# Local attention of a recurrent block in tiles of 64 array rows, with a new order of the work

## The chip, the cores and the metric

The kernel runs on the eight cores of one Trainium2 chip. Each core computes one of eight sequences and needs nothing of the others. The time is that of the slowest core, in device microseconds.

## The reference

The input is x (8, 512, 128). After a layer norm, two branches start from xn: a causal global attention with 16 heads of 8, and a stack of six layers. Each layer is a local attention with 16 heads of 64 over windows of 32 tokens and a feed-forward block. Their results are combined as x + s * silu(ffn).

```python
def local_attention(q, k, v):
    bq = q.reshape(b, h, nw, w, d)
    ...
    bk2, bv2 = (look(bk), look(bv))
    sim = jnp.einsum('bhwie,bhwje->bhwij', bq, bk2) * QK_SCALE
    sim = jnp.where(mask, -jnp.finfo(sim.dtype).max, sim)
    attn = jax.nn.softmax(sim, -1)
    out = jnp.einsum('bhwij,bhwje->bhwie', attn, bv2)
...
for i in range(DEPTH):
    x = attn_layer(shift_tokens(x), Wqkv[i], q_scale[i], k_scale[i], Wo[i]) + x
    x = ffn_layer(shift_tokens(x), ln_g[i], ln_b[i], W1[i], b1[i], W2[i], b2[i]) + x
...
x = x + s * g
```

`look` puts the 32 keys of the window before in front of a window's own, so each query sees 64 keys. Queries and keys are normalised to unit length, scaled and turned by rotary tables. `shift_tokens` moves half of the channels by one token, so a token tile needs its own and the tile before it from the layer below. All matmuls are fp32, but for the masks.

## The kernel before

The first 107 us or so are layer norm, global attention and its output (lines 259 to 377 and their like on the other engines). The rest is 24 **jobs**: job n is token tile t = n % 4 (128 tokens) of layer l = n // 4. The parts of a job are, with the engine and line that do most of it:

- `proj` 0 to 5: TensorE multiplies the tile by 512 columns of Wqkv each (L723) into one of the two banks of `pj`. For q and k, ScalarE squares (L394) and VectorE multiplies by the two rotary tables into `rots` (L534); for v, ScalarE copies (L390).
- `squares`, `norms`: VectorE sums the squares (L542) and finds 1/sqrt in twelve small steps (L550 to L565). GpSimd adds the two rotary halves (`add`, L301) and multiplies by the norms (`scale`, L309).
- `turn` 0 to 3: TensorE transposes q and k into bank `tq` (L731), ScalarE copies them out. Two heads (a pair) lie one above the other in the 128 partitions. For q, two copies of 64 partitions each (L408) leave zeros between the heads, so that a pair and a window make a block diagonal stationary operand of 128 rows and 64 columns. `tail` (GpSimd, L316) puts the last 32 keys of the tile before in front.
- `score` 0 and 1: a unit is two of the four windows. TensorE writes the mask into bank `sc` with one bf16 matmul (L740) and adds 16 matmuls of 128x64 by 64 columns (L746). VectorE takes the maximum (L577) and subtracts it (L581), ScalarE takes the exponential (L414), VectorE sums and inverts (`sum`, L586 and L590), GpSimd multiplies (L321).
- `turnp`, `pv`: p is transposed into bank `tp` (L756), copied out in two halves with zeros between them (L422), and 16 matmuls with 64 columns of v as stationary operand and 64 columns of p moving write bank `ob` (L770), which ScalarE copies to `oT` (L429). Unit 0's windows need the values shifted by 32 tokens: `vs`, which SyncE copies by DMA (`shift`, L236 and L238).
- `wo`, `mean`, `var`, `rstd`, `wide`, `up`, `down`: the output projection (L777), the residual (L597), a layer norm through matmuls (L785, L790, L793; GpSimd's power at L294; VectorE's `wide`, L603 and L606, writes the normalised xn), the feed-forward block (L803, gelu at L446, L614, L811) and the residual (L624), whose count `x_ffn` the first projection of job n + 4 waits for.

Each engine works through its own list of parts, in program order, with semaphore waits in between. The list is made ahead by `plan`: a part of kind `kind` with time `at` in the table `TIMES` stands, for job n, at PERIOD * n + at, and each engine's parts of all jobs are sorted by that. The numbers do nothing else. They decide which jobs' parts stand side by side on an engine, and four jobs are in flight at a time. SyncE's list has the shift, and after the last tile of a layer two loads into the buffers that this layer has left: the attention weights of layer l + 2 once `wo` has read them, and the feed-forward weights.

```python
elif kind == "wo" and t == TT - 1 and l + 2 < DEPTH:

    sp.wait_ge(y_ready, n + 1)
    sp.dma_start(wattn[:, l % 2, :], wattn_dram[128 * (l + 2):128 * (l + 3), :]).then_inc(wattn_in[l % 2], 16)
```

GpSimd's list has `tables` once a layer (`ltable`, L270): the rotary tables of a layer with its scales in them. Ahead of everything GpSimd clears a few buffers (L256, L259), qT and pT among them for their zeros. VectorE's layer norm at the start begins at L483; L484 is its second step.

## Time and profile before

| | |
|---|---|
| time, median of 3 runs | 600.84 us (600.78 to 601.37) |
| the profiled execution | 600.67 us |
| its span on the slowest core (5) | 598.9 us; the eight cores 589.6 to 598.9 |
| busy on core 5: TensorE, VectorE, ScalarE, GpSimd | 538.8, 486.9, 409.0, 357.3 us |
| matmul records and as many weight loads | 5644 |

The span reaches from the first to the last instruction of a core; the time adds 1.8 us around it. A matmul in fp32 stands as two matmul records and two weight loads (PEld), and a record's end is modelled, so a record lasts longer than the distance to the next start. L12 is line 12 of the kernel.

### The profile page before, as it was taken

How to read it: one execution, taken by the hardware profiler on the slowest of the kernel's cores; microseconds unless marked ns; L12 is line 12 of the kernel's file. 1: busy time of each engine (PE TensorE's matmuls, PEld its weight loads, DVE VectorE, ACT ScalarE, POOL GpSimd, SP SyncE). 2: the span in 40 equal slices, each digit the busy share in tenths (PEclk: the TensorE clock that was granted, in tenths of full speed). 3: DMA queues.
4: the chain of work that ended last, by engine and by line, in shares of the span. 5: the costliest groups of instructions: out<-in, count | busy, mean ns of one | idle time of the engine just before them, and what ended most of it. 6: DMA issues, size and time to landing. Idle time of an engine off the chain costs nothing.

```text
span 598.9 us, 15659 instructions; the slowest of 8 cores (589.6 to 598.9 us)
## 1 busy us (share of the span) xinstructions
PE 538.8 (90%) x5644; PEld 384.2 (64%) x5644; DVE 486.9 (81%) x1088; ACT 409.0 (68%) x815; POOL 357.3 (60%) x364
## 2 busy tenths in 40 slices
PE   0789999688999989999899999999999999999864
PEld 0456655235677657776577766776777767777753
DVE  7477878557899997999979999799998999999533
ACT  1575544246668867788767887588777887778742
POOL 7156656267856676656766667556757567566410
PEclk9899999978999999999999999899999999999978
DMA  8200000401100053010521105021041311101100
GB/s 232 90 2 2 1 2 1 150 26 37 37 14 25 2 177 96 16 36 2 176 73 37 38 2 177 25 87 36 2 174 28 85 37 30 37 7 31 37 2 19
DMA packets 7292, 31.23 MB, mean 52 GB/s; under 512 B 1136, under 2 KB 2544, under 8 KB 6448
## 3 DMA queue, kind: packets, MB, share of 16 engines
q1 hardware_dynamic: 7216, 30.22, 16.8%
q8 instruction: 47, 0.77, 0.5%
q14 instruction: 29, 0.24, 0.1%
HBM read 18.16 MB, written 0.26 MB: 31 GB/s over the span
## 4 chain that ended last, share of the span: by engine, by line
POOL 37%; issue 28%; DVE 19%; PE 14%; ACT 2%; DMA 0%; POOLq 0%; DVEq 0%; ACTq 0%
POOL rots L309 16%; POOL rots L301 10%; POOL p L321 6%; DVE n L542 4%; DVE rots L534 4%; PE sc L665 3%; PE fb L665 3%; POOL rstd L294 2%; DVE rtmp L560 2%; DVE rtmp L563 2%; DVE rn L565 2%; POOL ltable L270 2%; PE pj L723 1%; POOL kT L316 1%; PE tq L673 1%
## 5 line engine op out<-in xcount | busy, mean ns | idle before, releaser
L309 POOL TENSOR_TENSOR rots<-rots,rn 128x512 f32<-128x512 f32 x96 | 99.0, 1043 | 97.1 <-DVE rn L565 97.1
L723 PE MATMUL pj<-wattn,x 128*128 128x512 f32 x288 | 152.5, 632 | 3.9 <-DVE rots L534 3.7
L301 POOL TENSOR_TENSOR rots<-rots 128x512 f32<-128x512 f32 x96 | 121.3, 1275 | 24.3 <-DVE rots L534 24.3
L534 DVE TENSOR_TENSOR rots<-pj,ltable 128x1024 f32<-128x1024 f32 x96 | 116.9, 1219 | 21.2 <-ACT sq L394 19.7
L723 PEld LDWEIGHTS pj<-wattn,x 128*128 128x128 f32 x288 | 46.4, 194 | 40.8 <-issue 37.0
L278 POOL TENSOR_TENSOR p<-p,rinv 128x128 f32<-128x128 f32 (+3 forms) x64 | 46.1, 722 | 42.6 <-DVE rinv L509 41.8
L408 ACT COPY qT<-tq 64x512 f32<-64x512 f32 x96 | 55.6, 580 | 19.5 <-PE tq L731 19.0
L770 PEld LDWEIGHTS ob<-pT,vbuf 128*64 128x64 f32 x1536 | 49.6, 139 | 28.9 <-issue 24.2
L394 ACT ACTIVATE sq<-pj 128x512 f32<-128x512 f32 x96 | 57.9, 603 | 12.6 <-PE pj L723 11.8
L731 PE MATMUL tq<-ident,rots 128*128 128x128 f32 x384 | 59.9, 279 | 6.6 <-POOL rots L309 6.3
L321 POOL TENSOR_TENSOR p<-p,rinv 128x512 f32<-128x512 f32 x48 | 50.1, 1043 | 24.3 <-DVE rinv L590 24.3
L770 PE MATMUL ob<-pT,vbuf 128*64 128x64 f32 x1536 | 56.1, 227 | 7.5 <-DMA vbuf<-vbuf 7.5
L422 ACT COPY pT<-tp 64x512 f32<-64x512 f32 x96 | 55.2, 575 | 4.3 <-PE tp L756 3.7
L746 PEld LDWEIGHTS sc<-kT,qT 128*64 128x64 f32 x1536 | 49.4, 139 | 13.5 <-issue 13.5
L542 DVE TENSOR_REDUCE n<-sq 128x16 f32<-128x1024 f32 x48 | 57.9, 1206 | 0.0
L746 PE MATMUL sc<-kT,qT 128*64 128x64 f32 x1536 | 56.1, 227 | 0.0
L731 PEld LDWEIGHTS tq<-ident,rots 128*128 128x128 f32 x384 | 44.3, 142 | 12.4 <-POOL rots L309 7.3
L777 PE MATMUL tp<-oT,wattn 128*128 128x128 f32 x384 | 49.2, 281 | 0.9 <-ACT oT L429 0.9
L390 ACT COPY vbuf<-pj 128x512 f32<-128x512 f32 x48 | 28.3, 589 | 30.5 <-PE pj L723 30.5
L414 ACT ACTIVATE p<-p 128x512 f32<-128x512 f32 x48 | 30.1, 627 | 27.0 <-DVE p L581 27.0
L777 PEld LDWEIGHTS tp<-oT,wattn 128*128 128x128 f32 x384 | 44.7, 191 | 2.6 <-ACT oT L429 1.0
L577 DVE TENSOR_REDUCE nmax<-sc 128x8 f32<-128x512 f32 x48 | 33.0, 687 | 11.8 <-PE sc L746 11.8
(120 smaller groups left out, 984.4 us busy)
## 6 DMA issues: line engine op xcount, KB each, us to landing
wattn<-in_wattn SPq DMA_DIRECT2D x6, 2176.0 KB, 10.9
vbuf<-vbuf SPq DMA_DIRECT2D x24, 384.0 KB, 4.2
wffn<-in_wffn SPq DMA_DIRECT2D x6, 537.5 KB, 4.6
vbuf<-vbuf SPq DMA_DIRECT2D x18, 128.0 KB, 4.0
table<-in_table SPq DMA_DIRECT2D x1, 512.0 KB, 12.9
xtok<-in_x SPq DMA_DIRECT2D x1, 256.0 KB, 2.8
sq<-in_wo SPq DMA_DIRECT2D x1, 256.0 KB, 4.5
out<-rots SPq DMA_DIRECT2D x2, 128.0 KB, 1.9
```

Source lines behind the costliest of these rows:

```text
L301: nc.gpsimd.tensor_tensor(own, own, other, ALU.add).then_inc(added, 1)
L309: nc.gpsimd.tensor_tensor(r3, r3, rn[:, n % 2, at:at + H // 2].unsqueeze(2).broadcast_to([128, H // 2, DH]), ALU.mult).then_inc(normed, 1)
L321: nc.gpsimd.tensor_tensor(p3, p3, rinv[:, U % F_RING, :].unsqueeze(2).broadcast_to([128, 8, 2 * W]), ALU.mult).then_inc(pn_ready, 1)
L394: nc.scalar.activation(sq[:, qkv, 512 * a:512 * a + 512], pj[:, a, :], ACT.Square).then_inc(sq_ready, 1)
L408: done = nc.scalar.copy(qT[rows, t, half, :, r, :], src[rows, :, :].rearrange("p i (w q) -> p i w q", q=W))
L534: nc.vector.tensor_tensor(rots[:, qk::2, part].rearrange("p k (h d) -> p k h d", d=DH), src.unsqueeze(1).broadcast_to([128, 2, H // 2, DH] ...
L542: nc.vector.reduce_sum(n2[:, H * i:H * i + H], sq[:, i, :].rearrange("p (h d) -> p h d", d=DH), AX.X).then_inc(n2_ready, 1)
L723: mm(pj[:, i % 2, :], x[:, 128 * t:128 * t + 128], wattn[:, l % 2, 512 * i:512 * i + 512], start=True, stop=True).then_inc(proj_ready, 1)
L731: done = tr(tq[:, 0, 128 * i4:128 * i4 + 128], rot[:, qk, at:at + 128], ident[:, :])
L746: done = mm(sc[rows:rows + 64, 0, at:at + 2 * W], qT[:, t, pair, win, :, :], kT[:, t, pair, W * win:W * win + 2 * W], start=False, stop=(w ...
L770: done = mm(ob[rows:rows + 64, 0, at:at + 2 * W], values[:, t, DH * h:DH * h + DH], pT[:, U % 2, h, :, :], start=True, stop=True)
L777: done = mm(tp[:, 0, 0:128], wattn[:, l % 2, at:at + D], oT[:, n % 2, pair, :, :, :].rearrange("p a b c -> p (a b c)"), start=(pair == 0), ...
```

## The change

Scores and values are computed in smaller tiles of the array. A score matmul takes one head and one window, 64 rows by 32 columns, with the head's 64 keys moving; heads of odd and even number use the two halves of the rows, and pairs the four column groups, so eight tiles stand beside each other. The mask is written by eight bf16 matmuls of the same tile shape. A values matmul takes one window's 64 keys: 64 rows, 64 columns of v, and 32 columns of p moving; the two windows of a unit use the two row halves, the two heads of a pair the two column halves. There are 32 matmuls in place of 16 in each.

The two row halves write two different banks. `so` has two banks, and each holds scores in its first half and values in its second, in place of `sc` and `ob`. So TensorE waits, ahead of scores, until ScalarE has copied the values out, and ahead of values until VectorE has read the scores; the two counters `scored` and `valued` name which. q and p have no zeros between them any more: their two copies become one each (before L408 and L422), and the clearing of qT and pT goes. VectorE's maximum and its subtraction read the two banks through one access pattern of as many elements. The table of order is new for every engine; PERIOD is the same.

```diff
--- before.py
+++ after.py
@@ -31,34 +31,34 @@
 PERIOD = 18.48
 TIMES = {
     "sync": [
-        ("shift", 0, 62.26), ("wo", 0, 73.42), ("down", 0, 91.06),
+        ("shift", 0, 81.14), ("wo", 0, 103.05), ("down", 0, 152.01),
     ],
...
@@ -133,7 +133,7 @@
         rstd = sb("rstd", [128, 1])
         half_neg = sb("half_neg", [128, 1])
 
-        qT = sb("qT", [128, TT, PAIRS, 128 // W, 2, W])
+        qT = sb("qT", [128, TT, PAIRS, 128])
         kT = sb("kT", [128, TT, PAIRS, W + 128])
         vbuf = sb("vbuf", [128, 8, INNER])
         v, vs = vbuf[:, 0:4, :], vbuf[:, 4:8, :]
@@ -143,7 +143,7 @@
         psums = sb("psums", [128, F_RING, 8])
         rinv = sb("rinv", [128, F_RING, 8])
 
-        pT = sb("pT", [128, 2, H, 2, W])
+        pT = sb("pT", [128, 2, 4, 4, W])
         oT = sb("oT", [128, 2, PAIRS, 2, 2, W])
 
         xc = sb("xc", [128, 128])
@@ -171,8 +171,9 @@
         xtn, xtc, xtq = (rots[:, i, 0:S].rearrange("p (t c) -> p t c", t=TT) for i in range(3))
 
         pj, fb = ps("pj", 2), ps("fb", 2)
-        sc, tp, ob, tq = (ps(name, 1) for name in ("sc", "tp", "ob", "tq"))
-        sc1, tp1, ob1 = [sc[:, 0, :], fb[:, 0, :]], [tp[:, 0, :], tq[:, 0, :]], [ob[:, 0, :], fb[:, 1, :]]
+        so, tp, tq = ps("so", 2), ps("tp", 1), ps("tq", 1)
+        sc, ob = so[:, :, 0:256], so[:, :, 256:512]
+        sc1, tp1, ob1 = [so[:, 0, :], fb[:, 0, :]], [tp[:, 0, :], tq[:, 0, :]], [so[:, 1, :], fb[:, 1, :]]
 
         const_in, x_loaded, table_loaded = sem("const_in"), sem("x_loaded"), sem("table_loaded")
         wattn_in = [sem("wattn_in0"), sem("wattn_in1")]
@@ -203,7 +204,7 @@
         g_ready, gated, out_turned, res_ready = sem("g_ready"), sem("gated"), sem("out_turned"), sem("res_ready")
 
         block = ctx.enter_context(nc.Block())
-        NZERO = 6
+        NZERO = 4
 
 
         head_mask = lambda u: bo[:, 1 + u // 4 + 4 * (u % 4):2 + u // 4 + 4 * (u % 4)]
@@ -254,8 +255,7 @@
         def _(pool):
 
             nc.gpsimd.memset(v1, 0.0).then_inc(f_v_zeroed, 1)
-            for a, value in ((mean_w[:, :], 1.0 / D), (half_neg[:, :], -0.5), (kT[:, 0, :, 0:W], 0.0), (qT[:, :, :, :, :, :], 0.0),
-                             (pT[:, :, :, :, :], 0.0)):
+            for a, value in ((mean_w[:, :], 1.0 / D), (half_neg[:, :], -0.5), (kT[:, 0, :, 0:W], 0.0)):
                 nc.gpsimd.memset(a, value).then_inc(zero_ready, 1)
             pool.wait_ge(const_in, NCONST)
             pool.wait_ge(zero_ready, 1)
@@ -400,14 +400,8 @@
                     act.wait_ge(turned, 4 * n + i + 1)
                     src = tq[:, 0, :].rearrange("p (i c) -> p i c", c=128)
                     half = slice(4 * a, 4 * a + 4)
-                    if qk:
-                        done = nc.scalar.copy(kT[:, t, half, W:W + 128], src)
-                    else:
-                        for r in range(2):
-                            rows = slice(64 * r, 64 * r + 64)
-                            done = nc.scalar.copy(qT[rows, t, half, :, r, :],
-                                                  src[rows, :, :].rearrange("p i (w q) -> p i w q", q=W))
-                    done.then_inc(turn_out, 1)
+                    dst = kT[:, t, half, W:W + 128] if qk else qT[:, t, half, :]
+                    nc.scalar.copy(dst, src).then_inc(turn_out, 1)
                 elif kind == "score":
                     U = UNITS * n + i
                     act.wait_ge(shifted_ready, U + 1)
@@ -417,17 +411,12 @@
                     act.wait_ge(tp_ready, U + 1)
 
                     act.wait_ge(pv_ready, past(U - 1))
-                    for r in range(2):
-                        rows = slice(64 * r, 64 * r + 64)
-                        done = nc.scalar.copy(pT[rows, U % 2, :, r, :],
-                                              tp[rows, 0, :].rearrange("p (h q) -> p h q", q=W))
-                    done.then_inc(pt_ready, 1)
+                    nc.scalar.copy(pT[:, U % 2, :, :, :].rearrange("p b c q -> p (b c q)"), tp[:, 0, :]).then_inc(pt_ready, 1)
                 elif kind == "pv":
                     act.wait_ge(pv_ready, UNITS * n + i + 1)
 
                     act.wait_ge(y_ready, past(n - 1))
-                    nc.scalar.copy(oT[:, n % 2, :, :, i, :], ob[:, 0, :].rearrange("p (i w q) -> p i w q", i=PAIRS, q=W)
-                                   ).then_inc(o_ready, 1)
+                    nc.scalar.copy(oT[:, n % 2, :, :, i, :], ob.rearrange("p w (i q) -> p i w q", q=W)).then_inc(o_ready, 1)
                 elif kind == "mean":
                     act.wait_ge(mean_ready, n + 1)
 
@@ -571,14 +560,15 @@
                     nc.vector.tensor_scalar(var[:, :], fb[:, 0, 128:129], EPS, None, ALU.add).then_inc(var_copied, 1)
                 elif kind == "score":
                     U = UNITS * n + i
-                    s3 = sc[:, 0, :].rearrange("p (i k) -> p i k", i=8)
-                    p3 = p[:, U % F_RING, :].rearrange("p (i k) -> p i k", i=8)
+                    s4 = sc.rearrange("p b (i k) -> p b i k", k=2 * W)
+                    p4 = p[:, U % F_RING, :].rearrange("p (b i k) -> p b i k", b=2, k=2 * W)
+                    most = nmax[:, U % F_RING, :].rearrange("p (b i) -> p b i", b=2)
                     dve.wait_ge(sc_ready, U + 1)
-                    nc.vector.reduce_max(nmax[:, U % F_RING, :], s3, AX.X, negate=True).then_inc(mx_ready, 1)
+                    nc.vector.reduce_max(most, s4, AX.X, negate=True).then_inc(mx_ready, 1)
 
                     dve.wait_ge(tp_ready, past(U - F_RING + 1))
                     dve.wait_ge(mx_ready, U + 1)
-                    nc.vector.tensor_tensor(p3, s3, nmax[:, U % F_RING, :].unsqueeze(2).broadcast_to([128, 8, 2 * W]),
+                    nc.vector.tensor_tensor(p4, s4, most.unsqueeze(3).broadcast_to([128, 2, 4, 2 * W]),
                                             ALU.add).then_inc(shifted_ready, 1)
                 elif kind == "sum":
                     U = UNITS * n + i
@@ -704,6 +694,7 @@
 
             pe.wait_ge(zero_ready, NZERO)
             pe.wait_ge(edge_ready, 2)
+            scored, valued = 0, 0
             for kind, n, i in plan("pe"):
                 l, t = n // TT, n % TT
                 if kind == "proj":
@@ -733,19 +724,26 @@
                 elif kind == "score":
 
                     pe.wait_ge(shifted_ready, UNITS * n + i)
+
+                    pe.wait_ge(o_ready, valued)
                     pe.wait_ge(turn_out, 4 * n + 4)
                     if t:
                         pe.wait_ge(tail_ready, (TT - 1) * l + t)
                     first = 0 if t == 0 and i == 0 else 1
-                    mm(sc[:, 0, :], ident_b[:, :],
-                       lmask[:, first:first + 2, :].unsqueeze(1).broadcast_to([128, 4, 2, 2 * W]), start=True, stop=False)
-                    for w in range(2):
-                        win = i + 2 * w
-                        for pair in range(PAIRS):
-                            rows, at = 64 * (pair % 2), 2 * W * (pair // 2 * 2 + w)
-                            done = mm(sc[rows:rows + 64, 0, at:at + 2 * W], qT[:, t, pair, win, :, :],
-                                      kT[:, t, pair, W * win:W * win + 2 * W], start=False, stop=(w == 1 and pair >= PAIRS - 2))
+                    tiles = [(r, c) for c in range(4) for r in range(2)]
+                    for r, c in tiles:
+                        half = slice(64 * r, 64 * r + 64)
+                        mm(sc[32 * c:32 * c + 32, r, :], ident_b[half, 64 * r:64 * r + 32],
+                           lmask[half, first:first + 2, :].unsqueeze(1).broadcast_to([64, 2, 2, 2 * W]), start=True, stop=False)
+                    for g in range(2):
+                        for w in range(2):
+                            win, at = i + 2 * w, 2 * W * (2 * g + w)
+                            for r, c in tiles:
+                                half, pair = slice(64 * r, 64 * r + 64), 4 * g + c
+                                done = mm(sc[32 * c:32 * c + 32, r, at:at + 2 * W], qT[half, t, pair, W * win:W * win + W],
+                                          kT[half, t, pair, W * win:W * win + 2 * W], start=False, stop=(g == 1 and w == 1))
                     done.then_inc(sc_ready, 1)
+                    scored += 1
                 elif kind == "turnp":
                     U = UNITS * n + i
                     pe.wait_ge(pn_ready, U + 1)
@@ -759,17 +757,22 @@
                     U = UNITS * n + i
                     pe.wait_ge(pt_ready, U + 1)
                     pe.wait_ge(o_ready, U)
+
+                    pe.wait_ge(shifted_ready, scored)
                     if i == 0:
                         pe.wait_ge(vs_in[t], (32 if t else 16) * (l + 1))
                         pe.wait_ge(layers_zero, 1)
                     else:
                         pe.wait_ge(v_ready, 2 * n + 2)
                     values = v if i else vs
-                    for h in range(H):
-                        rows, at = 64 * (h % 2), 2 * W * (h // 2)
-                        done = mm(ob[rows:rows + 64, 0, at:at + 2 * W], values[:, t, DH * h:DH * h + DH],
-                                  pT[:, U % 2, h, :, :], start=True, stop=True)
+                    for pair in range(PAIRS):
+                        for r in range(2):
+                            for w in range(2):
+                                h, half = 2 * pair + r, slice(64 * w, 64 * w + 64)
+                                done = mm(ob[64 * r:64 * r + 64, w, W * pair:W * pair + W], values[half, t, DH * h:DH * h + DH],
+                                          pT[half, U % 2, 2 * r + pair // 4, pair % 4, :], start=True, stop=True)
                     done.then_inc(pv_ready, 1)
+                    valued += 1
                 elif kind == "wo":
                     pe.wait_ge(o_ready, UNITS * (n + 1))
                     for pair in range(PAIRS):
```

TensorE, in the layers: from the turn of p to `down`, before (L756 turn of p, L770 values, L731 turn, L803 up, L723 projection, L740 and L746 scores, L777 output projection, L811 down):

```order
L756 MATMUL tp<-ident,p 128x128 x4
L770 MATMUL ob<-pT,vbuf 64x64 x16
L731 MATMUL tq<-ident,rots 128x128 x4
L803 MATMUL fb<-xn,wffn 114x128 x2
L803 MATMUL fb<-xn,wffn 113x128 x2
L803 MATMUL fb<-xn,wffn 114x128 x2
L723 MATMUL pj<-wattn,x 128x512
L770 MATMUL ob<-pT,vbuf 64x64 x16
L740 MATMUL sc<-mask,ident_b 128x512
L746 MATMUL sc<-kT,qT 64x64 x16
L777 MATMUL tp<-oT,wattn 128x128 x8
L811 MATMUL fb<-ffbuf,wffn 128x128 x3
```

and in the change (L754 turn of p, L796 the spread of rstd, L722 turn, L772 values, L806 up, L736 and L743 scores, L780 output projection, L714 projection, L814 down):

```order
L754 MATMUL tp<-ident,p 128x128 x4
L796 MATMUL fb<-ident,rstd 128x128
L722 MATMUL tq<-ident,rots 128x128 x4
L772 MATMUL so<-pT,vbuf 64x32 x32
L806 MATMUL fb<-xn,wffn 114x128 x2
L806 MATMUL fb<-xn,wffn 113x128 x2
L806 MATMUL fb<-xn,wffn 114x128 x2
L736 MATMUL so<-mask,ident_b 32x256 x8
L743 MATMUL so<-kT,qT 32x64 x32
L780 MATMUL tp<-oT,wattn 128x128 x8
L714 MATMUL pj<-wattn,x 128x512
L814 MATMUL fb<-ffbuf,wffn 128x128 x3
```

The up projection now stands between a unit's values and the next scores, where a projection and the second values stood.

VectorE, from `var` to the norms, before (L571 var, L534 rotary product, L542 sum of squares, L603 and L606 `wide`, L550 first step of the norms):

```order
L571 TENSOR_SCALAR var<-fb 128x1
L534 TENSOR_TENSOR rots<-pj,ltable 128x2x512
L542 TENSOR_REDUCE n<-sq 128x16
L603 TENSOR_TENSOR diag<-xc,fb 128x128
L606 TENSOR_SCALAR xn<-diag,wffn 128x128
L534 TENSOR_TENSOR rots<-pj,ltable 128x2x512
L542 TENSOR_REDUCE n<-sq 128x16
L550 TENSOR_SCALAR n<-n 128x32
```

and in the change (L560 var, L523 product, L576 and L580 the second sum of p and its inverse, L531 sum of squares, L593 and L596 `wide`, L539 norms):

```order
L560 TENSOR_SCALAR var<-fb 128x1
L523 TENSOR_TENSOR rots<-pj,ltable 128x2x512
L576 TENSOR_REDUCE psums<-p 128x8
L580 RECIPROCAL rinv<-psums 128x8
L523 TENSOR_TENSOR rots<-pj,ltable 128x2x512
L531 TENSOR_REDUCE n<-sq 128x16
L523 TENSOR_TENSOR rots<-pj,ltable 128x2x512
L531 TENSOR_REDUCE n<-sq 128x16
L593 TENSOR_TENSOR diag<-xc,fb 128x128
L596 TENSOR_SCALAR xn<-diag,wffn 128x128
L539 TENSOR_SCALAR n<-n 128x32
```

`wide` has moved behind the second sum of squares, next to the norms, and a whole round of products lies between it and `var`.

SyncE's queue around the end of the first layer, before (L236 and L238 the shift of job 3, L242 the weights of layer 2, L236 the shift of job 4, L245 the feed-forward weights):

```order
L236 DMA vbuf<-vbuf 96x1024
L238 DMA vbuf<-vbuf 32x1024
L242 DMA wattn<-in_wattn 128x4352
L236 DMA vbuf<-vbuf 96x1024
L245 DMA wffn<-in_wffn 128x1075
```

and in the change (L237 and L239 the shift of job 3, L237 that of job 4, L243 the weights, L237 and L239 the shift of job 5):

```order
L237 DMA vbuf<-vbuf 96x1024
L239 DMA vbuf<-vbuf 32x1024
L237 DMA vbuf<-vbuf 96x1024
L243 DMA wattn<-in_wattn 128x4352
L237 DMA vbuf<-vbuf 96x1024
L239 DMA vbuf<-vbuf 32x1024
```

The shift of the next layer's first job has moved ahead of the weights.

## Rows read from the trace of the kernel before

**Rows 1.** The page, chain that ended last: shares of the span by engine.

```profile
POOL 37%; issue 28%; DVE 19%; PE 14%; ACT 2%; DMA 0%; POOLq 0%; DVEq 0%; ACTq 0%
```

**Rows 2.** Timeline, TensorE, two output projections: start us, length us, records.

```profile
342.47 2.05 PE L777 MATMUL tp<-oT,wattn 128*128 128x128 f32 x16
...
360.90 2.05 PE L777 MATMUL tp<-oT,wattn 128*128 128x128 f32 x16
```

**Rows 3.** Windows and groups, one pitch: busy (count) PE, PEld, DVE, ACT, POOL; clock.

```profile
339.50:357.93 18.43, 18.25 (x208) 13.48 (x206) 17.02 (x36) 14.83 (x28) 11.63 (x11) 1.00 0.01 2
...
L534 DVE TENSOR_TENSOR rots<-pj,ltable 128x1024 f32<-128x1024 f32 x4 | 4.9, 1218 | 0.4 <-ACT sq L394 0.3
...
L577 DVE TENSOR_REDUCE nmax<-sc 128x8 f32<-128x512 f32 x2 | 1.4, 684 | 0.2 <-PE sc L746 0.2
...
L790 PE MATMUL fb<-mean_w,xc 128*128 128x1 f32 x2 | 0.4, 246 | 0.2 <-ACT xc L438 0.2
```

**Rows 4.** Timeline, TensorE, the output projections of job 0 and job 21.

```profile
153.01 2.05 PE L777 MATMUL tp<-oT,wattn 128*128 128x128 f32 x16
...
549.86 2.05 PE L777 MATMUL tp<-oT,wattn 128*128 128x128 f32 x16
```

**Rows 5.** Timeline, waits (us, times, longest) and a window, around the end of layer 2.

```profile
362.98 0.33 SPq L242 DMA_DIRECT2D wattn<-in_wattn  x1
...
375.00 1.15 PE L770 MATMUL ob<-pT,vbuf 128*64 128x64 f32 x32 [1.92 <-DMA vbuf<-vbuf]
...
PE ob L770 <- DMA vbuf<-vbuf: 7.5, 4, 2.5
...
376.30:379.70 3.40, 3.40 (x17) 3.40 (x16) 2.31 (x13) 1.94 (x3) 0.53 (x1) 0.50 0.02 5
```

**Rows 6.** Timeline of the first 16 us.

```profile
2.90 6.93 POOL L259 MEMSET qT<- 128x8192 f32 x1
...
4.24 5.61 DVE L484 TENSOR_SCALAR st<-st 128x4 f32<-128x4 f32 x1
...
8.85 0.45 ACT L328 CAST mask<-p 128x320 bf16<-128x320 f32 x1
...
15.27 1.08 PE L648 MATMUL pj<-ident,rots 128*128 128x128 f32 x4 [15.27 <-DVE rots L490]
```

**Rows 7.** Timeline, TensorE, a unit's values, mask and scores; the third is a narrow window.

```profile
339.99 1.15 PE L770 MATMUL ob<-pT,vbuf 128*64 128x64 f32 x32
341.07 0.39 PE L740 MATMUL sc<-mask,ident_b 128*128 128x512 bf16 x1
...
341.39 0.28 PE L746 MATMUL sc<-kT,qT 128*64 128x64 f32 x2
...
341.39 1.15 PE L746 MATMUL sc<-kT,qT 128*64 128x64 f32 x32
```

**Rows 8.** Timeline, the global attention's values in four column tiles; first a narrow window.

```profile
104.54 0.32 PE L685 MATMUL fb<-rots,wattn 128*32 128x128 f32 x4 [0.78 <-DVE rots L517]
...
104.54 1.08 PE L685 MATMUL fb<-rots,wattn 128*32 128x128 f32 x32 [0.78 <-DVE rots L517]
```

**Rows 9.** Groups by line and form, whole span: busy us, mean ns, idle before.

```profile
L309 POOL TENSOR_TENSOR rots<-rots,rn 128x512 f32<-128x512 f32 x96 | 99.0, 1043 | 97.1 <-DVE rn L565 97.1
...
L542 DVE TENSOR_REDUCE n<-sq 128x16 f32<-128x1024 f32 x48 | 57.9, 1206 | 0.0
...
L408 ACT COPY qT<-tq 64x512 f32<-64x512 f32 x96 | 55.6, 580 | 19.5 <-PE tq L731 19.0
...
L404 ACT COPY kT<-tq 128x512 f32<-128x512 f32 x48 | 28.3, 589 | 1.3 <-PE tq L731 0.6
```

**Rows 10.** Timeline around xn, and all of L606: ns min/median/max.

```profile
354.30 1.28 POOL L301 TENSOR_TENSOR rots<-rots 128x512 f32<-128x512 f32 x1
354.33 1.33 DVE L606 TENSOR_SCALAR xn<-diag,wffn 128x128 f32<-128x128 f32 x1
...
L606 DVE TENSOR_SCALAR xn<-diag,wffn x24: 345/1330/2647, 164.2 to 589.1; 128x128 f32<-128x128 f32 x24
```

38 lines of the change are left out of this document (19 added, 19 removed).

## Prediction

> **What bounds the kernel now.** I read the chain of waits first. It is 37% GpSimd, 19% VectorE, 14% TensorE and 28% "issue" [rows 1]: no engine leads for long, so the chain only says that the layers, some 110 to 537 us, must be read as a steady state. Output projections of successive jobs (L777) start at 342.47 and 360.90: a pitch of 18.43 us per job [rows 2]. The table of windows for one pitch shows TensorE busy 18.25 of 18.43 us and VectorE 17.02 [rows 3]; the waits inside it are 0.2 us for TensorE (L790) and 0.3 + 0.2 us for VectorE, whose other 0.9 us are gaps of some 35 ns between dependent instructions [rows 3]. So **two engines bound the layers together**: TensorE could do a job in 18.43 - 0.2 = 18.2 us, VectorE in 18.43 - 0.5 = 17.9. ScalarE (14.8) and GpSimd (11.6) have room. A change that relieves TensorE alone is worth 0.3 us a job; the question is what it does for VectorE.
>
> The program's 598.9 us fall into: 0 to 153.0 us (the global attention and job 0 up to its L777), 153.0 to 549.9 us (21 pitches, 396.9 us), and 49.0 us of emptying [rows 4]. 21 x 18.43 is 387.0, so 9.9 us of the second part are not pitch. They are mostly one thing: the weights of a later layer go on the DMA queue at 362.98, job 12's shift of the values goes behind them, and TensorE waits for that shift until 375.00; four such waits sum to 7.5 us, and from 376.3 to 379.7, behind the one shown, the granted clock is 0.50, the level of 1.2 GHz [rows 5].
>
> **Part 1, memsets at the start.** The clearing of qT (6.93 us, L259) goes. VectorE's tiny L484 (128x4) starts at 4.24, takes 5.61 us and ends as that clearing ends; a far larger step of its kind takes 0.345 us when GpSimd is idle [rows 6, 10]. It stands on the path to the first transposes at 15.27, whose other input, the constants, is cast by 9.3 us [rows 6]. Without the clearing it should end by 4.5 and the transposes start near 9.9: **-5.4 us**. Bounds: 0 if another wait stands behind it, and no gain over 5.4. I take 5.4, for the other input comes at 9.3.
>
> **Part 2, scores on TensorE.** A unit is now one 128x512 mask matmul (0.32 us from its start to the next) and 16 matmuls, which stand as 32 records, and lasts from 341.07 to 342.47: 1.40 us [rows 7]. Two column tiles alternate; after the first pair 30 records take 1.15 - 0.28 = 0.87 us, 58 ns for each pair. The change makes 64 records of 64x32 with the same 64 moving columns on 8 tiles. If the eight run side by side as four column tiles do in L685 (four records start inside 104.53 to 104.57, and 32 take 1.08 us [rows 8]), 8 groups of 58 ns are 0.47 us; with the mask (8 matmuls, half as many columns, 0.13) and the change of tile shape (342.47 - 341.39 - 16 x 0.058 = 0.15) that is 0.75 us. Upper bounds: 1.3 us if the two row halves take turns, 2.1 us if 26 ns per record, the pace of L685, is a floor of issue. I take 0.75, nearest to the burst in L685: **-1.3 us per job** on TensorE.
>
> **Part 3, values on TensorE.** 32 records in 1.08 us now [rows 7]; then 64 records of 64x64 with 32 moving columns on 4 tiles. Each still loads 64 weight columns. If the load sets the 58 ns, 16 groups of four take 0.93 + 0.15 = 1.08 us, no gain; if the stream sets it, 0.65; if row halves take turns, 2.0. I take 1.08. So TensorE's floor is 18.2 - 1.3 = **16.9 us**.
>
> **Part 4, ScalarE.** The q copies (2 x 580 ns, twice a job) and the p copies, of the same shape, become one copy each, which costs 589 ns as the kT copy does [rows 9]: -2.3 us a job on an engine with 3.6 us of room. This is worth nothing by itself; it shortens a job's path from the turns to the scores and from p to the values by 0.6 us each.
>
> **Part 5, the new order, and VectorE.** xn (L606, 128x128) takes 1.33 us at the median and 0.345 at the least; in the row shown it starts just after GpSimd's add (L301, 354.30 to 355.58) and ends 0.08 us behind it [rows 10]. It waits for GpSimd. The old order puts it after one rotary product and one sum of squares, when GpSimd has two adds to do. The new one puts it after the fourth sum, two products and both sums of squares, straight before the norms. By then GpSimd has add, sum, scale, add and perhaps the tail behind it (1.28 + 1.04 + 1.04 + 1.28 + 0.4 = 5.0 us from the first product's end) and waits for those norms; VectorE gets there after 0.8 + 2 x 1.14 + 2 x 1.13 + 0.3 = 5.6 us (products 1.22 and sums of squares 1.21, less the 0.08 by which independent instructions overlap) [rows 3, 9, 10]. So xn meets an idle GpSimd and falls to 0.35: VectorE's floor is 17.9 - 1.0 = **16.9 us**. The margin is 0.6 us.
>
> Scores and values now share two banks, which adds two waits. Scores wait for ScalarE's copy of the job's last values (0.59): the up projection, 1.3 us, lies between them, so it is hidden; without that cover it costs 0.7. Values wait for VectorE's shift of the last score: that precedes the sum, the scaling and the turn of p that they wait for anyway.
>
> The two floors meet in one loop, which I walked once with the durations of the same pitch, from the first projection of a job at 0. ScalarE's square, VectorE's second score and var let the first product end at 3.3; values start at 5.0 when p is copied, the fourth projection runs to 7.0, its square to 7.75, the second sum of squares to 9.0 (0.3 us late), xn to 9.75, the up projection to 11.2, then scores, output projection, projection, down, scores, projection and mean, 0.75 + 1.8 + 0.93 + 0.67 + 0.75 + 0.95 + 0.2, to 17.2 us, the next job's first projection. x of three jobs before is ready at 17.05. The walk leaves out handovers; the pitch now is 0.23 over the larger floor, so I take **17.4 us**, 0.15 over the walk. 21 pitches: 365.4 us.
>
> **Part 6, the DMA queue.** In the new order the next job's shift is issued ahead of the weights, and the one behind them has over a pitch before its values are due: the 7.5 us of waits and the slow clock behind them go. GpSimd's tables (2.3 us, five times) now stand where it has 1.3 us of slack: 0.5 us each stays, 2.5 of the 9.9.
>
> **The sum.** Profiled time 600.67 us (span 598.9; the median of the runs, 600.84, is 0.17 above). Start -5.4; the first job's path to L777, two q copies and a score, about -1.5; the 21 pitches 396.9 to 365.4 + 2.5, -29.0; emptying, the same savings on one job's path, about -1.8. Together -37.7: **563 us**.
>
> **Rivals.**
> - A (forecast): pitch 17.0 to 17.8, 21 x 0.4 = 8.4 us either way: 555 to 572. Chance 0.50.
> - C, xn still waits: GpSimd runs 0.6 us late, VectorE's floor stays 17.9 and the pitch 18.1. For it: the margin is small and the median of 24 xn is the slow one. Gain 5.4 + 7.4 + 3.3 + 21 x 0.33 = 23: 578. Chance 0.20.
> - D, the new waits or the loop through x hold the pitch at 18.4: only start and queue are gained, 587. Against it: the walk finds both waits covered. Chance 0.14.
> - B, **slower**: row halves take turns. No row shows two row halves at work at once. Scores 1.3, values 2.0: TensorE 18.2 - 4.96 + 2.6 + 4.0 = 19.9 us. 21 x 1.45 = 30.5, less 12.8 from start and queue: 618. It decides from a pitch of 19.0 on, where 21 pitches eat up those 12.8. Chance 0.08.
> - E, slower: records start no faster than one in 26 ns, L685's mean. Scores 2.1, values 1.9: TensorE 21.2 us, 21 x 2.8 = 58 less 12.8, near 646. Against it: the burst of rows 8. Chance 0.06.
>
> A rule of the Trainium skill speaks for E: TensorE: Matmul & The Clock Gate, in the section on 56 and 53.3 ns, says that starts of matmuls never come closer than about 25 ns however few columns they have. In rows 8 four start within 0.04 us, so it doesn't hold here between tiles; over a whole block of L685 the trace cannot refute it, since 26 ns is also what four tiles give. By the rule 128 records for a scores unit and a values unit would last 3.2 us in place of the 1.4 us that I take.
>
> That the change does less than it says is the 0.02 left: a time within 0.2%, about 1.2 us, which is what a measurement of this kernel can tell from no change.
>
> **How the numbers follow.** The likeliest case gives 563. A, C and D hold 0.84, all faster; B and E 0.14, slower; 0.02 the same. The range takes A's low end with 2 us for values limited by the stream and goes up through C and D to 592: 553 to 592. B and E lie above it, A's own range is 555 to 572.
>
> **What would show it.** Right: L484 under 0.3 us; a scores unit near 0.75 and a values unit near 1.08; xn at 0.35; no wait of the values for the shift; L777 every 17.4 us. Wrong: scores over 1.3 or values near 2 (B, E); xn still at 1.3 (C); TensorE or VectorE idle over 1 us a job in front of scores or values (D).

## The result and the profile after

The changed kernel takes 566.54 us (median of 4 runs, 565.07 to 568.43), the kernel before 600.81 beside it: a ratio of 0.9435, with a 95% interval of 0.9402 to 0.9467. The forecast was 563 in a range of 553 to 592. The profiled execution took 566.5 us, with a span of 564.7 on its slowest core, 0. Where some runs of a kernel had cores at a lower granted clock than the rest, the times and ratios below are those of its other runs.

From the page of the changed kernel, the instruction queue and the chain of waits by engine; the chain answers to [rows 1]:

```profile
q8 instruction: 74, 1.21, 0.9%
...
PE 76%; issue 10%; DVE 8%; ACT 4%; DMA 1%; POOL 0%; DVEq 0%; ACTq 0%; POOLq 0%
```

The chain was a mixture led by GpSimd, at 37%; now TensorE holds 76% of it. The timeline of TensorE gives the output projections (L780) of jobs 0 and 21 and of two jobs between (with these narrow windows, the lengths are those of the records inside):

```profile
148.42 0.58 PE L780 MATMUL tp<-oT,wattn 128*128 128x128 f32 x1
...
394.07 0.38 PE L780 MATMUL tp<-oT,wattn 128*128 128x128 f32 x1
...
411.40 0.38 PE L780 MATMUL tp<-oT,wattn 128*128 128x128 f32 x1
...
516.11 0.71 PE L780 MATMUL tp<-oT,wattn 128*128 128x128 f32 x4
```

| part, us | before, core 5 [rows 4] | forecast | after, core 0 |
|---|---|---|---|
| to job 0's output projection | 153.0 | 146.1 | 148.4 |
| 21 pitches | 396.9 | 367.9 | 367.7 |
| emptying | 49.0 | 47.2 | 48.6 |
| one pitch | 18.43 | 17.4 | 17.33 |

So the middle came out as forecast, and the 3.5 us that are missing lie in the start (2.3) and the emptying (1.4). The table sets the slowest core of one trace beside the slowest of the other, and cores differ: over all eight, job 0's output projection starts at 152.1 us on average before and at 147.6 after, and the emptying lasts 50.2 and 48.4. One pitch in the table of windows, columns as in [rows 3]:

```profile
376.50:393.83 17.33, 17.10 (x369) 12.97 (x356) 16.30 (x37) 12.48 (x24) 13.84 (x12) 1.00 0.12 34
```

TensorE idles for 0.23 us of 17.33. VectorE idles for 1.03, most of it the short gaps between its dependent steps.

The units in TensorE's timeline, scores first, then the turns (L722), values and what stands between them; they answer to [rows 7]:

```profile
410.51 0.30 PE L736 MATMUL so<-mask,ident_b 64*32 64x256 bf16 x8
410.63 0.84 PE L743 MATMUL so<-kT,qT 64*32 64x64 f32 x64
...
417.99 0.63 PE L722 MATMUL tq<-ident,rots 128*128 128x128 f32 x4
418.46 1.02 PE L714 MATMUL pj<-wattn,x 128*128 128x512 f32 x2
419.45 0.63 PE L722 MATMUL tq<-ident,rots 128*128 128x128 f32 x4
...
421.21 0.60 PE L722 MATMUL tq<-ident,rots 128*128 128x128 f32 x4
421.74 1.14 PE L772 MATMUL so<-pT,vbuf 64*64 64x32 f32 x64
422.81 1.12 PE L714 MATMUL pj<-wattn,x 128*128 128x512 f32 x2
```

A scores unit lasts from 410.51 to 411.40, 0.89 us (it was 1.40), a values unit from 421.74 to 422.81, 1.07 (it was 1.08). The 64 scores records start within some 0.62 us (0.84 less one record of 0.22): 77 ns for each group of eight tiles, against 58 for each pair before.

xn, by its line (minimum, median, maximum in ns; then who waited for it, in us and times):

```profile
L596 DVE TENSOR_SCALAR xn<-diag,wffn x24: 345/345/347, 163.3 to 554.9; 128x128 f32<-128x128 f32 x24
...
  PEld fb L806: 7.5, 21
  PE fb L806: 5.1, 21
```

All 24 are short now; in [rows 10] the median was 1330. The start, to be read beside [rows 6]:

```profile
4.54 0.69 DVE L472 TENSOR_REDUCE st<-xtok 128x4 f32<-128x512 f32 x1 [3.65 <-DMA xtok<-in_x]
5.26 0.17 DVE L473 TENSOR_SCALAR st<-st 128x4 f32<-128x4 f32 x1
...
11.10 1.09 PE L638 MATMUL pj<-ident,rots 128*128 128x128 f32 x4 [11.10 <-DVE rots L479]
```

The small subtraction (L484 before, L473 now) takes 0.17 us in place of 5.61. The gain is smaller by what x landed later: here L472 starts at 4.54, in the trace of before its counterpart L483 starts at 3.52. No wait of the values for the shift is left.

### The profile page after: what moved, and what is told of

It reads as the page before. It is cut to its first block, busy times and chain, and to the rows that moved or that the text cites. A ratio compares the mean times of both kernels' runs of the same rounds, so it can differ in the third digit from the quotient of the medians.

```text
span 564.7 us, 22437 instructions; the slowest of 8 cores (559.8 to 564.7 us)
## 1 busy us (share of the span) xinstructions
PE 513.7 (91%) x9052; PEld 373.6 (66%) x9052; DVE 463.7 (82%) x1088; ACT 352.1 (62%) x719; POOL 349.1 (62%) x362
## 3 DMA queue, kind: packets, MB, share of 16 engines
q1 hardware_dynamic: 7216, 30.22, 17.5%
## 4 chain that ended last, share of the span: by engine, by line
PE 76%; issue 10%; DVE 8%; ACT 4%; DMA 1%; POOL 0%; DVEq 0%; ACTq 0%; POOLq 0%
PE pj L714 24%; PE tp L780 8%; PE fb L806 6%; PE tq L722 6%; PE so L743 5%; PE so L772 5%; PE so L655 4%; PE fb L814 3%; PE fb L655 3%; ACT sq L394 2%; PE tp L754 2%; PE so L736 2%; DVE xn L596 1%; PE tp L663 1%; PE tq L663 1%
## 5 line engine op out<-in xcount | busy, mean ns | idle before, releaser
L714 PE MATMUL pj<-wattn,x 128*128 128x512 f32 x288 | 157.1, 629 | 6.6 <-DVE rots L523 6.4
L523 DVE TENSOR_TENSOR rots<-pj,ltable 128x1024 f32<-128x1024 f32 x96 | 117.0, 1220 | 16.1 <-ACT sq L394 7.8
L722 PEld LDWEIGHTS tq<-ident,rots 128*128 128x128 f32 x384 | 46.5, 143 | 41.0 <-issue 39.5
L321 POOL TENSOR_TENSOR p<-p,rinv 128x512 f32<-128x512 f32 x48 | 50.2, 1045 | 33.0 <-DVE rinv L580 33.0
L531 DVE TENSOR_REDUCE n<-sq 128x16 f32<-128x1024 f32 x48 | 58.3, 1214 | 6.2 <-ACT sq L394 6.2
L722 PE MATMUL tq<-ident,rots 128*128 128x128 f32 x384 | 58.8, 276 | 2.6 <-issue 1.4
L772 PEld LDWEIGHTS so<-pT,vbuf 64*64 64x64 f32 x3072 | 51.1, 138 | 13.6 <-ACT pT L414 9.0
L772 PE MATMUL so<-pT,vbuf 64*64 64x32 f32 x3072 | 56.7, 223 | 3.6 <-ACT pT L414 1.4
L714 PEld LDWEIGHTS pj<-wattn,x 128*128 128x128 f32 x288 | 44.8, 195 | 16.8 <-issue 13.5
L419 ACT COPY oT<-so 128x512 f32<-128x512 f32 x48 | 28.1, 586 | 39.2 <-PE so L772 39.2
L780 PE MATMUL tp<-oT,wattn 128*128 128x128 f32 x384 | 51.0, 288 | 0.0
L780 PEld LDWEIGHTS tp<-oT,wattn 128*128 128x128 f32 x384 | 46.6, 198 | 2.2 <-issue 0.2
L806 PE MATMUL fb<-xn,wffn 128*114 128x128 f32 (+1 forms) x288 | 38.9, 287 | 5.4 <-DVE xn L596 5.1
L743 PE MATMUL so<-kT,qT 64*32 64x64 f32 x3072 | 41.0, 225 | 0.0
L424 ACT ACTIVATE xc<-fb 128x128 f32<-128x128 f32 x24 | 6.7, 278 | 53.0 <-PE fb L788 53.0
L806 PEld LDWEIGHTS fb<-xn,wffn 128*114 128x114 f32 (+1 forms) x288 | 34.0, 183 | 8.0 <-DVE xn L596 7.5
L571 DVE TENSOR_TENSOR p<-so,nmax 128x512 f32<-128x512 f32 x48 | 33.2, 692 | 5.3 <-DVE nmax L567 0.5
L743 PEld LDWEIGHTS so<-kT,qT 64*32 64x32 f32 x3072 | 37.6, 106 | 0.0
```

The lines of the kernel that those rows point to most:

```text
L321: nc.gpsimd.tensor_tensor(p3, p3, rinv[:, U % F_RING, :].unsqueeze(2).broadcast_to([128, 8, 2 * W]), ALU.mult).then_inc(pn_ready, 1)
L523: nc.vector.tensor_tensor(rots[:, qk::2, part].rearrange("p k (h d) -> p k h d", d=DH), src.unsqueeze(1).broadcast_to([128, 2, H // 2, DH] ...
L531: nc.vector.reduce_sum(n2[:, H * i:H * i + H], sq[:, i, :].rearrange("p (h d) -> p h d", d=DH), AX.X).then_inc(n2_ready, 1)
L714: mm(pj[:, i % 2, :], x[:, 128 * t:128 * t + 128], wattn[:, l % 2, 512 * i:512 * i + 512], start=True, stop=True).then_inc(proj_ready, 1)
L722: done = tr(tq[:, 0, 128 * i4:128 * i4 + 128], rot[:, qk, at:at + 128], ident[:, :])
L743: done = mm(sc[32 * c:32 * c + 32, r, at:at + 2 * W], qT[half, t, pair, W * win:W * win + W], kT[half, t, pair, W * win:W * win + 2 * W], ...
```

## Experiments

### Order and tiles, each alone

`old_tiles_new_sync` is the kernel before with one row of the table changed:

```diff
-        ("shift", 0, 62.26), ("wo", 0, 73.42), ("down", 0, 91.06),
+        ("shift", 0, 81.14), ("wo", 0, 103.05), ("down", 0, 152.01),
```

> The kernel before with the new order on SyncE alone: the shift of the next layer's first job goes on the queue ahead of the weights. Theory (the prediction's part 6): the four waits of TensorE for the shift, 7.5 us, and the slow clock behind them go, the pitch stays 18.43 us: about 593 us, 591 to 595. Rival: the wait only changes its place (the feed-forward weights, which now go on the queue later, or a GpSimd table that comes due at the same time hold the layer's first job instead): 598 to 601 us.

Measured: 592.78 us, ratio 0.9852 (0.9812 to 0.9893). From job 0's output projection at 152.1 to job 21's at 539.6 pass 387.5 us, against 396.9: 20 of the 21 pitches lie between 18.43 and 18.45, where before five of them lay between 18.7 and 22.1. No wait of TensorE for the shift is left, as the theory said. Part 6 of the prediction stands on its own.

`old_tiles_new_order` is the kernel before with all five rows of the table changed, `new_tiles_old_order` the changed kernel with all five rows of before.

> The old tiles (scores 128x64, values 128x64, cleared q and p) with the whole new order on all five engines. Theory: xn falls from 1.33 to 0.35 us and the queue's waits go, but TensorE still needs 18.2 us a job, so the pitch goes from 18.43 to about 18.3: 600.8 less 7.5 for the queue and 3 for the pitch, 590 us, 586 to 594. Rival: the order is what the change is worth and the tiles little: under 575 us. Second rival: the new order needs the shorter scores to close its loop through x, and the pitch rises over 18.6: 598 us or more.

> The new tiles, shared banks and unpadded q and p in the old order of all five engines. Theory: TensorE's floor falls to 16.9 us, but xn still meets a busy GpSimd and takes 1.33 us, so VectorE holds the pitch near 18.0 (17.9 to 18.2), and the queue's 7.5 us stay: 600.8 less 5 for the start, 2 for the first job, 21 x 0.4 = 8: 586 us, 582 to 592. Rival: tiles alone bring the gain, a pitch of 17.4 and 575 us or less. Second rival: with the shared banks the old order makes scores and values wait for each other, pitch over 18.5: 597 us or more.

Measured: 633.95 us, ratio 1.0537 (1.0499 to 1.0576), and 600.93 us, ratio 0.9986 (0.9961 to 1.0012). Both theories fell. For the first, the time is that of the second rival (a pitch of 20.12), though the next section finds another reason than scores alone; for the second, the pitch is 18.30, a little above the theory's, and the time far above. The order alone makes the kernel 5% slower, the tiles alone change nothing that can be measured, and together they save 34 us. For the second, the list of waits shows part of the reason:

```profile
PE so L772 <- DMA vbuf<-vbuf: 12.4, 5, 3.3
```

On the slowest core the waits for the shift grew from 7.5 to 12.4 us, and on average over the eight cores from 4.2 to 7.2. So that queue was taken out next. `new_tiles_old_order_new_sync` has the old order on four engines and the new row on SyncE:

> The new tiles in the old order, with SyncE's order alone new. Theory: the waits for the shift (12.4 us on the slowest core of the run before) go, the pitch stays at the 18.30 us that VectorE sets with xn at 1.33: 149 + 21 x 18.3 + 49 + 1.8 = 584 us, 581 to 587; what is left to 566 is the order of the other four engines. Rival: with the queue freed the pitch falls as well, 575 us or less. Second rival: the slow cores of that run were slow for another reason, 592 us or more.

Measured: 586.96 us, ratio 0.9743 (0.9711 to 0.9775), pitch 18.30: near the theory's 584. One pitch, with xn at 1.33:

```profile
294.76:313.06 18.30, 17.37 (x351) 12.94 (x350) 17.02 (x37) 12.66 (x24) 14.20 (x14) 1.00 0.21 62
```

With SyncE's order new in both, the tiles take the time from 592.78 to 586.96 us. What remains to 566.5 is 20.5 us, and it needs the order of the other four engines. Most of it is pitch: 21 x (18.30 - 17.33) is 20.4. Between the traces of the two slowest cores the 21 pitches differ by 16.7 us, as the change loses some of its gain to pauses (see below), and the emptying by 4.3.

### The copies and the length of a scores unit

The trace of `old_tiles_new_order` has a pitch of 20.12 us with TensorE waiting for ScalarE's copies, which the old layout makes in two halves of 64 rows. `copies_in_halves` puts those halves into the changed kernel and leaves the rest; `q_copies_in_halves` does so for q alone:

```diff
-                    nc.scalar.copy(dst, src).then_inc(turn_out, 1)
+                    if qk:
+                        done = nc.scalar.copy(dst, src)
+                    else:
+                        for r in range(2):
+                            rows = slice(64 * r, 64 * r + 64)
+                            done = nc.scalar.copy(dst[rows], src[rows])
+                    done.then_inc(turn_out, 1)
...
-                    nc.scalar.copy(pT[:, U % 2, :, :, :].rearrange("p b c q -> p (b c q)"), tp[:, 0, :]).then_inc(pt_ready, 1)
+                    for r in range(2):
+                        rows = slice(64 * r, 64 * r + 64)
+                        done = nc.scalar.copy(pT[rows, U % 2, :, :, :].rearrange("p b c q -> p (b c q)"), tp[rows, 0, :])
+                    done.then_inc(pt_ready, 1)
```

> The changed kernel with ScalarE's copies of q (two a job) and of p (two a job) each made in two copies of 64 rows again, 1.16 in place of 0.59 us; tiles, layout and order stay. Theory after the run of the old tiles in the new order (pitch 20.12 us, TensorE waiting 0.9 us a job for the q copies and 1.2 for the p copies): these copies lie on the chain of the new order, the pitch goes from 17.33 to about 18.8, 598 us, 590 to 606. Rival, part 4 of the prediction (the saving on ScalarE is worth nothing by itself): 566 to 569 us.

> The changed kernel with ScalarE's two copies of q a job in halves of 64 rows, those of p whole. With both in halves the pitch was 19.28. Theory: q and p each lie on the chain once for each copy, 4 x 0.58 less what waits cover: q alone gives a pitch near 18.2 (17.33 + 0.9, the wait of TensorE for the q copies), 588 us. Rival: only p's copies are on the chain: 17.3 to 17.5, 567 us. Second rival: q's alone explain it all: 19.0 or more, 605 us.

`masks_five_times` lengthens TensorE alone: the loop that adds the mask to a scores unit runs five times (`for again in range(5)`, with `start=(again == 0)`).

> The changed kernel with the mask of each scores unit added five times in place of once: some 0.48 us more of TensorE in each of two units a job, the rest the same. Theory: TensorE is now the bound, and what the scores tiles saved there counts in full: 24 x 0.96 = 23 us more, 589 us, 586 to 593, pitch 18.3. Rival: VectorE and the loop through x are as near (floor 16.9), and half or less shows: 578 us or less.

Measured: with both copies in halves 613.22 us, ratio 1.0186 (1.0147 to 1.0225); with q's alone 590.71 in one run; with five masks 590.63, ratio 0.9807 (0.9767 to 0.9847). The masks' theory held. Those of the copies held in their sense, and their prices were too low: both copies take the pitch to 19.28 (18.8 forecast), q's alone to 18.45 (18.2), so q's cost 1.12 us, p's add 0.83, and both lie on the chain. One window of a pitch each: both copies (core 5), q alone, five masks (core 0), and `old_tiles_new_order`:

```profile
300.00:319.28 19.28, 17.42 (x350) 12.81 (x349) 16.56 (x37) 14.48 (x27) 11.59 (x11) 1.00 0.20 59
```

```profile
300.00:318.45 18.45, 17.42 (x349) 12.82 (x348) 16.39 (x37) 13.74 (x26) 11.96 (x12) 1.00 0.20 60
```

```profile
260.00:278.20 18.20, 17.91 (x413) 13.84 (x412) 16.40 (x37) 12.43 (x23) 12.01 (x12) 1.00 0.21 65
```

```profile
380.00:400.12 20.12, 18.26 (x209) 13.27 (x208) 16.68 (x37) 14.98 (x28) 12.07 (x14) 1.00 0.48 138
```

In the timeline of TensorE in `copies_in_halves` (L731 turn, L763 turn of p, L781 values), the wait stands in brackets:

```profile
308.31 0.60 PE L731 MATMUL tq<-ident,rots 128*128 128x128 f32 x4
...
310.32 0.63 PE L731 MATMUL tq<-ident,rots 128*128 128x128 f32 x4 [0.33 <-ACT qT L409]
...
312.66 0.63 PE L731 MATMUL tq<-ident,rots 128*128 128x128 f32 x4 [0.41 <-ACT qT L409]
313.76 1.13 PE L781 MATMUL so<-pT,vbuf 64*64 64x32 f32 x64 [0.48 <-ACT pT L422]
...
317.69 1.14 PE L781 MATMUL so<-pT,vbuf 64*64 64x32 f32 x64 [0.65 <-ACT pT L422]
```

These four waits sum to 1.87 us, and the pitch rose from 17.33 by 1.95; ScalarE is busy for 14.5 of 19.3 us, far from full. The new order sets the first three turns 1.46 and 1.76 us apart (417.99, 419.45, 421.21 above), with one projection or little more between them: that just covers a copy of 0.59 us, and not one of 1.16. TensorE's length counts too. From the first mask to the first score pass 0.12 us in the change (410.51 to 410.63 above) and 0.56 with five masks:

```profile
271.51 0.74 PE L737 MATMUL so<-mask,ident_b 64*32 64x256 bf16 x40
272.07 0.84 PE L745 MATMUL so<-kT,qT 64*32 64x64 f32 x64
```

So each of two units grows by 0.44 us, and the pitch by 0.87. (The time grows by more than 21 such steps, as this kernel's pauses are longer.) The two prices add up: 17.33 + 1.95 + 0.84 (TensorE's 18.26 less 17.42) is 20.12, the pitch of the old tiles in the new order.

### Is it xn that holds the old order?

In `new_tiles_old_order_new_sync` VectorE is busy for 17.02 us of the pitch with xn at 1.33, and its run's theory took that for the bound. Two kernels shorten xn in its place: `old_order_xn_other_form` by another instruction (`scalar_tensor_tensor`, with the bias broadcast as a tensor), `old_order_xn_from_psum` by another place for its input:

```diff
-                    link(nc.vector.tensor_tensor(diag[:, :], xc[:, :], fb[:, 0, 256:384], ALU.mult))
+                    link(nc.vector.tensor_tensor(fb[:, 0, 384:512], xc[:, :], fb[:, 0, 256:384], ALU.mult))
...
-                    nc.vector.tensor_scalar(xn[:, :], diag[:, :], wffn[:, l % 2, VEC_AT:VEC_AT + 1],
+                    nc.vector.tensor_scalar(xn[:, :], fb[:, 0, 384:512], wffn[:, l % 2, VEC_AT:VEC_AT + 1],
```

> The new tiles in the old order with the new order on SyncE (587 us, pitch 18.30), and xn computed by another kind of instruction: scalar times tensor plus tensor, as the steps of the gate are, in place of tensor times scalar plus scalar. Those steps take 0.3 us beside a busy GpSimd. Theory (xn's wait for GpSimd is what holds the old order at 18.3): xn takes 0.3 us in its old place, VectorE's floor falls by 1.0, and the pitch goes to TensorE's 16.9 plus the uncovered wait of the scores for the copy of the values (0.75): 17.3 to 17.7, 570 us, 565 to 575. Rival: the old order needs more than that, for instance the copies or the loop through x set 18.0 or more: 581 us or more. Second rival: this form waits for GpSimd too: no change, 587.

> The new tiles in the old order with the new order on SyncE (587 us, pitch 18.30), and the product that xn reads written to a free part of its PSUM bank instead of SBUF; xn keeps its form and place. The gate's steps and var read PSUM and take 0.3 and 0.12 us beside a busy GpSimd, while xn took 1.33 and, in its other form, 1.40 from SBUF. Theory: xn takes 0.35 to 0.4 us, VectorE's floor falls by 1.0, and the pitch goes to TensorE's 16.9 plus the uncovered 0.75 of the scores: 17.3 to 17.7, 570 us, 565 to 575; the new order is then worth little more than xn's place. Rival: xn is short, but the copies or the loop through x hold the old order at 18.0 or more: 580 us or more. Second rival: xn writes SBUF and waits all the same: 587.

Measured: 587.11 us, ratio 0.9755 (0.9719 to 0.9792), with xn still at 1.39 at the median; and 587.33 us, ratio 0.9762 (0.9701 to 0.9822), with xn at 0.41. Timeline rows of the first (core 3), then xn, the window, and TensorE and ScalarE rows of the second:

```profile
305.36 2.56 POOL L301 TENSOR_TENSOR rots<-rots 128x512 f32<-128x512 f32 x2
305.38 1.40 DVE L596 SCALAR_TENSOR_TENSOR xn<-diag,wffn 128x128 f32<-128x128 f32 x1
```

```profile
306.18 1.28 POOL L301 TENSOR_TENSOR rots<-rots 128x512 f32<-128x512 f32 x1
306.22 0.41 DVE L596 TENSOR_SCALAR xn<-fb,wffn 128x128 f32<-128x128 f32 x1
```

```profile
294.76:313.06 18.30, 17.37 (x354) 12.94 (x349) 16.21 (x36) 12.67 (x24) 14.24 (x14) 1.00 0.20 62
```

```profile
310.28 1.14 PE L772 MATMUL so<-pT,vbuf 64*64 64x32 f32 x64
311.49 0.59 ACT L419 COPY oT<-so 128x512 f32<-128x512 f32 x1
312.17 0.30 PE L736 MATMUL so<-mask,ident_b 64*32 64x256 bf16 x8 [0.75 <-issue]
```

In the first kernel the second rival holds: this form waits too. In the second the theory fell where it mattered: VectorE lost 0.8 us of work and the pitch stayed at 18.30 to the hundredth, so xn's wait isn't what holds it. The rows point to TensorE: 17.37 busy and 0.93 idle, of which 0.75 is the scores' wait in the last row. The profile names "issue" there, but the wait ends just behind ScalarE's copy of the values (311.49 + 0.59), for which the shared banks make the scores wait. In the old order nothing stands between the last values and the scores. No run takes this wait away, so that it holds the old order is read from the rows and not isolated.

`xn_earlier` is the changed kernel with `wide` one place ahead on VectorE (`("wide", 0, -36.96)` for -35.83).

> The changed kernel with VectorE's step wide (the spread of the scale and xn) one place earlier, ahead of the second sum of squares, where VectorE waits 0.3 us for ScalarE. Theory: GpSimd's add ends (424.66) as xn gets there, xn stays at 0.35 us, the norms start when they did, and TensorE's wait for xn ahead of the up projection (7.5 us in all) goes: pitch 17.0, 560 us, 557 to 563. Rival: xn meets that add and takes over 1 us, the second sum of squares and the norms come later: pitch 17.5 to 18, 570 to 580. Second rival: the wait goes, but TensorE finds the next one (p's copies) in its place: 565 to 567.

Measured: 568.67 us, ratio 0.9445 (0.9416 to 0.9474): no difference from the change. TensorE's list of waits (PEld is its weight load) shows that another wait took the place of xn's, as in the second rival, though not that for p's copies:

```profile
PEld fb L814 <- DVE ffbuf L604: 21.3, 24, 1.2
```

The wait for xn ahead of the up projection has fallen from 7.5 to 1.0 us, and the one for the gate ahead of `down` is 21.3, where it was 9.4 in the change. TensorE loses less than its load waits: the projection ahead of `down` now lasts 1.05 us to the next start, in place of 0.86 (413.29 to 414.15 in the change), 0.19 us a job; the wait for xn had cost 5.1 us over 21 jobs, 0.24 each.

```profile
308.50 1.02 PE L714 MATMUL pj<-wattn,x 128*128 128x512 f32 x2
309.55 0.94 PE L814 MATMUL fb<-ffbuf,wffn 114*128 114x128 f32 x6
```

### The start and the pauses at the ends of layers

`clears_back` adds clears of the size of the old one (of qT and of kT, 7936 elements a partition) where the old one stood.

> The changed kernel with clears of 7936 elements a partition put back where the clearing of q stood (they change nothing that is read). Theory: VectorE's first small subtraction waits behind them again, 5 us in place of 0.17, and everything after it moves by 4 to 5.5 us: 571 us, 570.5 to 572. Rival: something else holds the start too (the constants for the first turn, GpSimd's centring matrix), and less than 2.5 us of it shows at the end: 567 to 569 us.

Measured: 568.78 us, ratio 0.9461 (0.9423 to 0.9498), 2.2 us over the change; by the intervals of the two ratios they can't be told apart. Timeline:

```profile
2.90 3.52 POOL L260 MEMSET qT<- 128x4096 f32 x1
...
4.42 2.02 DVE L474 TENSOR_SCALAR st<-st 128x4 f32<-128x4 f32 x1
6.35 3.32 POOL L260 MEMSET kT<- 128x3840 f32 x1
...
8.65 1.05 DVE L478 TENSOR_SCALAR st<-st 128x4 f32<-128x4 f32 x1
```

Here the clear is two instructions. The first small step ends with the first of them (6.44 and 6.42), a later one with the second (9.70 and 9.67), and the steps between ran beside it, so 2.7 us were lost and not 5.4. The traces decide what the time can't: the first transposes start at 12.9 us on all eight cores, where they start at 10.0 to 11.1 in the change, as x lands, and at 15.3 on all eight before. The time lies nearer to the rival; the mechanism is the theory's.

`weights_in_pieces` cuts each load of the attention weights into four column pieces, each with its own DMA.

> The changed kernel with each load of the attention weights in four column pieces (557 KB in place of 2.2 MB), in the layers the last three each behind two more projections of a later job. Theory: TensorE's pauses of 0.5 to 1.6 us at the ends of layers are instruction fetches (16 KB packets) that wait beside the 10 us weights transfer; in pieces none lasts over 0.3 us, and the slowest core gains its 1.5 to 3 us: 564 us, 562 to 565.5. Rival: the pauses come from elsewhere (TensorE's queue, the tables' step on GpSimd) and stay: 566 to 568.

Measured: 572.42 us, ratio 0.9514 (0.9477 to 0.9551), slower than the change. First a pause of the change (TensorE, and SyncE's issue of the weights ahead of it), then the longest in this kernel (core 5; L779 values):

```profile
202.85 0.34 SPq L243 DMA_DIRECT2D wattn<-in_wattn  x1
...
212.21 0.55 PE L722 MATMUL tq<-ident,rots 128*128 128x128 f32 x3 [1.36 <-issue]
```

```profile
206.81 5.01 SPq L250 DMA_DIRECT2D wattn<-in_wattn  x3
...
217.32 0.54 PE L779 MATMUL so<-pT,vbuf 64*64 64x32 f32 x19 [3.86 <-issue]
```

The pauses stayed and grew. Three of the pieces went out back to back, so the weights kept the queue as long as before, in more packets (9808 on the queue for 7216). The run doesn't tell whether pieces that are truly spread would help.

## Why the prediction came out as it did

- **Part 1, the clear: right in its mechanism, 1.2 us too large.** L473 fell to 0.17, and the transposes came 4.2 us earlier, not 5.4. With the clear gone they start some 6.5 us after x lands, on each of the eight cores, and on this one x landed 1.0 us later. Job 0's output projection gained 4.6 of the 6.9 forecast. The other term of that, 1.5 us on the first job's path, failed: from the transposes to job 0's output projection pass 136.9 us on average over the cores before and 137.0 after.
- **Part 2, scores: 0.89 us for 0.75.** Neither row halves in turn (B) nor a floor of 26 ns (E) occurred: 64 starts in 0.62 us are 10 ns each. The rule of the Trainium skill that was weighed for E (TensorE: Matmul & The Clock Gate, the section on 56 and 53.3 ns) doesn't hold between these tiles. The step that was off is the 58 ns a group, which measured 77. Twice 0.14 us a job puts TensorE's floor near 17.2 us in place of 16.9; the window shows 17.10 busy.
- **Part 3, values: 1.07 for 1.08**, the value taken.
- **Part 4 failed.** "Worth nothing by itself" holds for ScalarE's load, and not for the path in the new order: there, making the copies in halves again costs 1.95 us a job, 46 us in all, more than any other piece. (In the old order the new tiles and the whole copies together move the pitch only from 18.43 to 18.30.) The walk of part 5 had the short copies in it ("values start at 5.0 when p is copied") and so came out right, but they were never priced as a condition of the new order.
- **Part 5: the pitch is right, the reason given for it isn't the one that decides.** xn fell to 0.345 as argued. But with the new tiles in the old order, xn at 0.41 leaves the pitch at 18.30. There, by the rows, TensorE's uncovered wait for the copy of the values decides, the very 0.7 us that part 5 named as the price without the up projection as cover. Of the 0.97 us that the new order takes from this pitch, 0.70 are TensorE's idle time (0.93 to 0.23) and 0.27 its busy time (17.37 to 17.10), in which parts of waits hide, as a record's end is modelled: by the starts, the values ahead of the scores take 1.89 us in the old order (310.28 to 312.17) and a unit without a wait 1.07. That the walk's 17.4 lies so near 17.33 is partly luck, as it goes by a TensorE floor that is 0.2 us too low and adds 0.15 for handovers. Whether xn at 1.33 would hold the new order near 18 wasn't tried.
- **Part 6: right**: alone it is worth 8.9 us by the ratio, and 9.4 between the two traces' 21 pitches.
- **The sum** hit the middle part to 0.2 us partly by luck: the tables cost less than the 2.5 us set aside, and TensorE's pauses, which the prediction didn't foresee, took up some 2.9 us on the slowest core (pitches of 19.02, 17.99 and 17.92 for 17.33). The emptying gained 0.4 us in the table and not 1.8, but the core traced before had one of the shortest: on average over the cores it gained 1.7.

Rival D's mechanism, the new waits, is what the rows of the old order show; in the new one both are covered, as the walk had it.

## What to carry to other kernels

An order that is tuned to one set of durations can be worth more than the instructions it sorts, and harm the ones it wasn't made for: here order alone cost 5%, tiles alone gave nothing (1% with SyncE's new order in both), both together saved 5.7%. So price each duration at its place in the order (what stands between this instruction and the one that waits for it), also on an engine with room. And when a wait is named as the bound, shorten that instruction alone before believing it.
